# A recommender tower on one core: dot products in four stretches, two layer banks, a tenth table picked by TensorE

**Trace summary.** The page is one execution under the profiler, slowest core; times in us unless marked ns, Lnnn a source line. Parts: engine busy times, 40 slices in busy tenths (PEclk is TensorE's granted clock), DMA queues, the critical chain, the costliest instruction groups (busy, mean ns, idle before and its releaser), DMA issues.

```text
span 379.6 us, 13453 instructions
## 1 busy us (share of the span) xinstructions
PE 344.2 (91%) x6084; PEld 301.2 (79%) x6084; DVE 224.1 (59%) x195; ACT 170.8 (45%) x295; POOL 267.4 (70%) x284
## 2 busy tenths in 40 slices
PE   0766799999999999999999999999999999959947
PEld 0765688988888889888888889888888889738836
DVE  4799897966575848575565848475556756011010
ACT  3334424554543545364535445363544444624622
POOL 5777777777777777777777777777777777777300
PEclk9999999999999999999999999999999999969978
DMA  7987744333332353324332353325332332221100
GB/s 180 291 261 265 172 107 106 87 101 91 79 86 71 70 112 83 85 66 112 82 85 73 74 107 82 84 66 111 86 78 73 81 85 58 52 57 52 36 4 0
DMA packets 25453, 36.51 MB, mean 96 GB/s; under 512 B 8731, under 2 KB 19236, under 8 KB 25397
## 3 DMA queue, kind: packets, MB, share of 16 engines
q0 software_dynamic: 8960, 18.37, 19.4%
q1 hardware_dynamic: 15860, 16.13, 16.8%
q10 hardware_dynamic: 576, 1.16, 1.0%
HBM read 35.63 MB, written 0.01 MB: 94 GB/s over the span
## 4 chain that ended last, share of the span: by engine, by line
PE 86%; issue 4%; ACT 3%; DVE 2%; DMA 2%; POOL 2%; DVEq 0%; SPq 0%; ACTq 0%
PE pick L533 24%; PE pick L534 19%; PE layer L595 17%; PE dots L550 11%; PE turned L513 9%; PE pick L595 4%; POOL rows L225 2%; ACT packed L348 2%; PE layer L565 2%; DMA ids_of<-in_picked_ids 1%; DVE onehot L469 1%; DMA rows<-in_tbl,index 1%; PE numbers L565 1%; ACT pickedT L326 1%; DVE lo L478 1%
## 5 line engine op out<-in xcount | busy, mean ns | idle before, releaser
L225 POOL DMA_INDIRECT rows<-in_tbl,index x272 | 259.6, 954 | 85.4 <-issue 81.1
L469 DVE TENSOR_TENSOR onehot<-ids_of,numbers 128x1024 fp32r<-128x1024 int32 (+1 forms) x152 | 188.7, 1257 | 99.6 <-PE pick L534 94.7
L533 PE MATMUL pick<-onehot,hi 128*128 128x256 f32 x632 | 172.1, 306 | 20.0 <-DVE lo L478 10.7
L534 PE MATMUL pick<-onehot,lo 128*128 128x256 f32 x632 | 158.7, 285 | 0.0
L533 PEld LDWEIGHTS pick<-onehot,hi 128*128 128x128 f32 x632 | 121.7, 193 | 27.7 <-issue 10.0
L534 PEld LDWEIGHTS pick<-onehot,lo 128*128 128x128 f32 x632 | 122.3, 193 | 0.2
L326 ACT COPY pickedT<-pick 128x256 f32<-128x256 f32 x76 | 28.4, 374 | 77.4 <-PE pick L534 77.4
L313 ACT COPY eT<-turned 128x512 f32<-128x512 f32 (+2 forms) x80 | 49.4, 622 | 26.0 <-PE turned L513 25.1
L550 PEld LDWEIGHTS dots<-eT 128*27 128x27 f32 x4096 | 41.3, 105 | 21.3 <-issue 11.0
L550 PE MATMUL dots<-eT 128*27 128x27 f32 x4096 | 54.2, 191 | 2.8 <-issue 2.1
L513 PE MATMUL turned<-ident,rows 128*128 128x128 f32 x280 | 45.6, 281 | 3.8 <-DMA rows<-in_tbl,index 3.1
(11 more groups left out here) (30 smaller groups left out, 104.0 us busy)
## 6 DMA issues: line engine op xcount, KB each, us to landing
ids_of<-in_picked_ids SPq DMA_DIRECT2D x76, 128.0 KB
rows<-in_tbl,index POOLq DMA_INDIRECT x272
eT<-in_picked SPq DMA_DIRECT2D x4, 512.0 KB, 6.9
pickedT<-in_picked SPq DMA_DIRECT2D x2, 640.0 KB, 4.0
pickedT<-in_picked ACTq DMA_DIRECT2D x2, 512.0 KB, 5.8
pickedT<-in_picked SPq DMA_DIRECT2D x2, 512.0 KB, 7.4
w1s<-in_w SPq DMA_DIRECT2D x1, 768.0 KB
w2s<-in_w SPq DMA_DIRECT2D x1, 512.0 KB
```

Source lines behind the costliest of these rows:

```text
L225: pool.indirect_dma_start(rows[:, n % 2, a, :], None, all_tables[f], bass.IndirectOffsetOnAxis(ap=index[:, n, f:f + 1].bitcast(U32), axis= ...
L469: nc.vector.tensor_tensor(onehot[:, i % RING, 0:n, :], ids_of[:, at % ID_SLOTS, :].unsqueeze(1).to_broadcast([128, n, UNIT]), numbers[:, c ...
L533: nc.tensor.matmul(bank[:, 0:UNIT], hi[:, part], onehot[:, i % RING, c, :], start=first, stop=False)
L534: op = nc.tensor.matmul(bank[:, 0:UNIT], lo[:, part], onehot[:, i % RING, c, :], start=False, stop=last)
```

**Timings so far.**

- median of 3 runs: 383.66 us (380.88 to 384.28)
- profiled execution, its own time: 381.36 us
- its span, first to last instruction: 379.6 us
- mean granted TensorE clock: 0.982
- busy: PE / PEld / DVE / ACT / POOL: 344.2 / 301.2 / 224.1 / 170.8 / 267.4 us
- chain that ended last: PE 86%, waiting to issue 4%, ACT 3%, DVE 2%, DMA 2%, POOL 2%

**Computes.**

```python
e = stack([tbl_f[ids[:, f]] for f in range(27)], axis=1)     # 2048 x 27 x 128
dot = einsum('bnd,bmd->bnm', e, e)                            # 27 x 27 products per sample
z = dot.reshape(2048, -1)[:, tri]                             # 351 pairs i < j
h = concatenate([z, dense_ctx], axis=1)                       # 351 + 16 = 367
h = maximum(h @ W_top1 + b_top1, 0)                           # 367 -> 512
h = maximum(h @ W_top2 + b_top2, 0)                           # 512 -> 256
y = h @ W_top3                                                # 256 -> 1
```

**Modification.**

- `LAST_IN` is 1 to 7: the tenth table is picked for every unit but the first. 79 picks instead of 76, 274 gathers instead of 280.
- `RUNS` is 4: the dot products of a tile stand in 4 stretches of 32 samples' matmuls instead of 8 of 16. Each stretch is followed by the transposes of the next tile's group, then by two or three bunches of picks.
- Two banks `layer0`, `layer1` alternate over results and pair transposes of the loop (`RESULTS`, `wait_bank`); for that the two banks `turned` become one. In the end part the second is `pick[1]`.
- The output layer is split in four column groups: 8 matmuls of 64 columns instead of 2 of 256, with the output in partitions 0, 32, 64, 96; its wait, and that of the second layer, is taken term by term.
- Six bunches (3, 7, 11, 15, 19, 23) are made by ScalarE: |row - id| per chunk, then relu(1 - x).
- Tile 0 is transposed after the first nine picks, between those of unit 1.
- The order of tiles 14 and 15 is new: the first-layer results of the last whole trip stand between dot products of tile 15, and all gathered groups of tile 15 ahead of them.

```diff
-LAST_IN = (1, 3, 5, 7)
+LAST_IN = range(1, UNITS)
+BY_SCALAR = [3, 7, 11, 15, 19, 23]
-TURN_EARLY = 6
-RUNS = 8
+RUNS = 4
-SLOTS_BEFORE_LAST_RUN = 5
+SLOTS_BEFORE_LAST_RUN = 6
+def results_in(n):
+    u = n // 2 - 1
+    if n % 2:
+        return [(u, 2), (u, 3)] * (u >= 0) + [("pairs", n - 1)] + [(u, 4), (u, 5)] * (u >= 0)
+    return [(u - 1, 6)] * (u >= 1) + [("pairs", n - 1)] * (n < TILES - 2) + [(u, 0), (u, 1)] * (n < TILES - 2)
+RESULTS = [result for n in range(1, TILES - 1) for result in results_in(n)]
-        ys = sb("ys", [1, 2, UNIT])
-        turned = [pb(f"turned{k}") for k in range(2)]
+        ys = sb("ys", [128, 2, UNIT // GROUPS])
+        turned = pb("turned")
-        layer = pb("layer")
+        layer = [pb(f"layer{k}") for k in range(2)]
@@ ScalarE
+            def one_hots(i):
+                u, k, chunks = bunch(i)
+                n, at = len(chunks), i // BUNCHES
+                act.wait_ge(ids_loaded[at % ID_SLOTS], 16 * (at // ID_SLOTS + 1))
+                act.wait_ge(onehot_used, i - RING + 1)
+                for c, chunk in enumerate(chunks):
+                    op = nc.scalar.activation(onehot[:, i % RING, c, :], ids_of[:, at % ID_SLOTS, :], ACT.Abs,
+                                              bias=row_of[:, chunk:chunk + 1], scale=-1.0)
+                op.then_inc(distance_ready, 1)
+                act.wait_ge(distance_ready, made_by_scalar(i + 1))
+                nc.scalar.activation(onehot[:, i % RING, 0:n, :], onehot[:, i % RING, 0:n, :].bitcast(F32), ACT.Relu,
+                                     bias=1.0, scale=-1.0).then_inc(onehot_by_scalar, 1)
@@ ScalarE, the nine first picks
                 if k + 2 < NP:
                     split_high(k + 2)
+                if BUNCHES * (k + 1) + 1 in BY_SCALAR:
+                    one_hots(BUNCHES * (k + 1) + 1)
                 copy_picks(BUNCHES)
@@ TensorE, dense_layer, output layer
-                    terms = [(w3s[:, c:c + 1], h2[:, c, 0:n]) for c in range(H2C)]
+                    each = n // GROUPS
+                    for c in range(H2C):
+                        pe.wait_ge(layer_copied, MLP * trip + H1C + c + 1)
+                        for g in range(GROUPS):
+                            op = nc.tensor.matmul(bank[g * GROUP:g * GROUP + 1, 0:each], w3s[:, c:c + 1],
+                                                  h2[:, c, g * each:(g + 1) * each], start=c == 0, stop=c == H2C - 1,
+                                                  tile_position=(0, g * GROUP))
@@ TensorE, start of the loop
+                dot_products(n - 1, 0)
                 turn_rows(n, 0)
-                dot_products(n - 1, 0)
                 picks(b[0])
-                dot_products(n - 1, 1)
                 picks(b[1])
-                dot_products(n - 1, 2)
+                dot_products(n - 1, 1)
+                turn_rows(n, 1)
```

More of the change, by code:

```diff
@@ L31, with made_by_scalar @@
 RING = 3
+BY_SCALAR = [3, 7, 11, 15, 19, 23]
 ID_SLOTS = 4
 RAW = 4
-TURN_EARLY = 6
 SLOTS = 10
-SKIPPED = 7
-RUNS = 8
+SKIPPED = 5
+RUNS = 4
 RUN = HALF * 2 // RUNS
-SLOTS_BEFORE_LAST_RUN = 5
+SLOTS_BEFORE_LAST_RUN = 6
+def made_by_scalar(count):
+    return sum(1 for i in BY_SCALAR if i < count)
 def bunches_in(n):
@@ L197, in zT_columns, with turned_bank @@
             return slice(t0 % ZT_TILES * TILE, (t0 % ZT_TILES + t1 - t0) * TILE)
+        def turned_bank(n, j):
+            return pick[1] if n >= TILES - 2 and (NB * (n - TILES + 2) + j) % 2 else turned
         def layer_place(trip, m):
             t0, t1 = TRIPS[trip]
-            bank = layer if trip < ROTATING else [layer, pick[0], pick[1]][(MLP * (trip - ROTATING) + m) % 3]
+            bank = (layer[RESULTS.index((trip, m)) % 2] if trip < ROTATING
+                    else [layer[0], layer[1], pick[0]][(MLP * (trip - ROTATING) + m) % 3])
             return bank, (t1 - t0) * TILE
-        def results_before(n):
-            return max(0, MLP * ((n + 1) // 2 - 1) + (H1C if n % 2 == 0 else 0))
         def pairs_bank(n):
-            return layer if n < TILES - 3 else numbers
+            return layer[RESULTS.index(("pairs", n)) % 2] if n < TILES - 3 else numbers
         all_tables = tables | {PICKED[-1]: picked_tables[-1].rearrange("p (c d) -> (p c) d", d=DIM)}
@@ L369, in copy_layer @@
                         act.wait_ge(y_stored[trip % 2], 16 * (trip // 2))
-                    op = nc.scalar.copy(ys[:, trip % 2, 0:n], bank[0:1, 0:n])
+                    op = nc.scalar.copy(ys[:, trip % 2, 0:n // GROUPS], bank[:, 0:n // GROUPS])
                 op.then_inc(layer_copied, 1)
@@ L553, in dot_products, with wait_bank @@
                 op.then_inc(dots_filled, 1)
+            def wait_bank(result):
+                e = RESULTS.index(result)
+                if e >= 2:
+                    kind, at = RESULTS[e - 2]
+                    if kind == "pairs":
+                        pe.wait_ge(zT_copied, at + 1)
+                    else:
+                        pe.wait_ge(layer_copied, MLP * kind + at + 1)
             def turn_pairs(n):
@@ L687, in _ @@
-            for run in range(RUNS // 2, RUNS):
-                dot_products(n + 1, run)
+            dense_layer(WHOLE, 1)
+            dot_products(n + 1, 0)
+            dense_layer(WHOLE, 2)
+            dot_products(n + 1, 1)
+            dot_products(n + 1, 2)
+            dense_layer(WHOLE, 3)
+            dot_products(n + 1, 3)
+            dense_layer(WHOLE, 4)
+            dense_layer(WHOLE, 5)
             turn_pairs(n + 1)
+            dense_layer(WHOLE, 6)
             for m in range(MLP):
```

194 lines of the change are left out of this document (94 added, 100 removed).

**Estimate beforehand.** POOL's gathers, PE's backlog and the tail were taken to set the end: span 379.6 less 7.5 (POOL), 3.2 (backlog), 2.4 (tail's last part), plus 0.3 (its first), is 366.8; with 1.8 around it 368.6, forecast 369, range 365 to 377.

**After the run.** The kernel now needs 2.4% less time.

| | before | changed |
|---|---|---|
| median, us | 382.95 (380.88 to 384.28, 4 runs) | 372.23 (372.05 to 372.50, 4 runs) |
| ratio, 95% | | 0.9758 (0.9721 to 0.9795) |
| profiled execution, span | 379.6 | 370.7 (its own time 372.5) |
| gathers, last one starts | 280, 354.49 | 274, 348.83 |
| loop entered, left | 57.45, 326.44 | 54.68, 317.75 |

The change takes 2.4% off, 10.7 us. The forecast of 369.0 is 3.2 us low, and its range of 365 to 377 holds the time.

A forecast was written before the change was run, and what follows sets the result against it.

The forecast's parts named there:

- Gathers: On POOL, 280 gathers become 274 at 1.25 us each: 7.5 us less, the last one starting at 347.0.
- POOL sets the end: Main case, 65%: POOL's gathers fix the end and PE keeps up; its own range is 366 to 372 us.
- without a single pause: Claim that POOL gathers every 1.25 us, running flat out from 3.2 to 355.4 us in the kernel before.
- Start: First nine picks: ScalarE's bunches let the loop be entered 4 us earlier, near 53.5 instead of 57.5; ends 0 and -6.
- Loop: PE's loop work changes by -4.9 us in sum, ends -8 and +8; PE leaves the loop at 317.
- Tile 14 and between: PE idles before tile 14's rows, 5 us or more, then needs 17.2 us and is ready before tile 15's last rows.
- Tail: Behind the last rows: 8.3 us from last transpose to pair transpose, then 9.0 us to the end at full clock.
- to spare: PE reaches tile 15's last rows at 346.5, before they come at 349.5: 3.0 us of margin.
- PE starves: Rival, 5%: PE waits for instructions as twice as many dot products come at once; 0.57 us per double stretch gives 390.
- Only the gathers count: Rival, 12%: the new end does no better than the old, only the gathers' 7.5 us remain: 374 to 376 us.
- the backlog: PE transposes the last gathered rows 3.2 us late in the kernel before; forecast to go entirely.
- PE stays behind: Rival, 13%: double stretches cost 0.90, the start gives nothing, the pair transpose waits; PE leaves at 325 to 334: 369 to 377.

The follow-up runs named there:

- old_units: Changed kernel with the tenth table picked for units 1, 3, 5, 7 only, so 280 gathers again: 378.28 us.
- vec_all_units: Changed kernel with all bunches made by VectorE and the tenth table picked for unit 0 too, 272 gathers: 369.88 us.
- changed_again: The changed kernel run once more without edits, in the third batch: 373.43 us, ratio 0.9788 to the kernel before.
- seven_stretches: Changed kernel with RUNS = 8 and the loop's dot products in seven stretches instead of four, end part as changed: 372.81 us.
- vec_all_early: Changed kernel, all bunches by VectorE, tenth table picked for all units, tile 0's first group transposed after the eighth pick: 369.64 us.
- vec_spread: Changed kernel, all bunches by VectorE, one first-layer result between any two of tile 15's four stretches of dot products: 370.06 us.
- quarter_lo: Changed kernel with all bunches made by VectorE and each `lo` subtraction cut in four: 369.64 us.
- vec_tail_fill: Changed kernel, all bunches by VectorE, trip 7's results 1 and 2 ahead of tile 15's last rows, 3 ahead of its dot products: 370.01 us.
- before_new_units: Kernel before with only the tenth table picked for units 1 to 7: 384.9 us, ratio 1.0077.

**Why the prediction was right, and where it was 3 us off.**

**Gathers, and that POOL sets the end: right.** old_units moves the end by 5 to 6 us with the six gathers, and PE's loop may end 5 us later without cost (vec_all_units). The step was 1.25 us, but the last gather started at 348.83, not 347.0. The 1.8 us are POOL's meetings with `lo` (4.5 us of delay instead of 2.6) to within 0.1; the gather of 13.48 shows one in the trace of before already, so that POOL gathers "without a single pause" was not quite so, and I had looked at steps far from the first picks only. That it was 1.8 us in this trace and 2.7 in changed_again is chance of phase.

**Start: wrong in its worth.** The loop is entered 2.8 us earlier, not 4. How much of it is ScalarE's is not settled: two pairs give 0.7 and 2.5, the four traces with its bunches enter the loop at 52.6 to 54.7, and four with the same start without them at 55.2 to 57.9. My price for a bunch was right (2.8), and a rate of 6.2 us per two tables was bettered in the middle; what I left out is the chain at either end of the picks. And I left out POOL: the edit costs more than it gives, by 1.6 and 3.3 us in two comparisons, because it brings more gathers under a `lo`.

**Loop: right in sum.** It is 5.9 us shorter against 4.9, with the output layer at -3.1 against -3.3. The terms do not come out one by one. The double stretches saved 3 to 4 us against seven places, and the step from eight places to seven, with the transposes directly behind the dot products, was not run alone. The transposes' column fell by 5.2 us where I had 0.8, but each column holds the change-over to the next kind of work, so that this is the order's and not theirs alone. That the sum came out so near is in part luck.

**Tile 14 and between: right.** PE idles 5.6 us for tile 14's rows, where 5 or more was the mark. From tile 14's first dot products at 331.14 PE was done at 348.56, 17.4 us of work against 17.2, and then waited for rows, as said.

**Tail: the step that failed.** From the last transpose to the pair transpose I had 8.3 us; it took 10.57. I had subtracted the 1.55 us in which PE waits for instructions as if they went with the old order, and had added three layer results at 0.75 each, the price at full clock. Neither came out. The table takes the same stretch in four traces; a layer result is counted from its start to the next record:

| us | sum | three layer results | wait for instructions | rest |
|---|---|---|---|---|
| forecast | 8.3 | 2.25 | 0 | 6.05 |
| changed | 10.57 | 3.59 | 1.23 | 5.75 |
| seven_stretches | 9.03 | 2.50 | 1.00 | 5.53 |
| old_units | 9.38 | 3.43 | 0.12 | 5.83 |
| vec_all_early | 10.73 | 2.69 | 2.40 | 5.64 |

The rest is what I had, less 0.2 to 0.5. The layer results cost 1.2 to 1.3 us more than forecast where the clock falls to half behind the last rows (changed and old_units: one result takes 1.58 us), and 0.3 to 0.4 more where it stays full (seven_stretches and vec_all_early: 0.76 to 0.97 each). In the changed kernel PE waits 1.49 and 0.58 us for rows just before, which it did not before the change: 2.1 of the 3.0 us "to spare" came as idle time. Such a wait does not always bring the half clock: seven_stretches waits 1.04 and 0.53 us there and keeps its clock. What decides it is not shown.

The wait for instructions is between 0 and 2.7 us in the traces with about this order (0.04 in vec_spread, 2.71 in quarter_lo), more where the clock is full (1.00 to 2.71) than where it is at half (0.04 to 1.23). With nothing between the stretches they still take 4.7 us in vec_tail_fill, 2.33 of it in one wait. That PE's instructions arrive too slowly there, so that faster work waits longer, is my reading of "issue" in these rows; what limits their arrival stays open. The part behind the pair transpose was right, 8.84 us against 9.0, and at full clock.

In the sum: 366.8, plus 1.8 for POOL, plus 2.3 for the tail, less 0.2, is 370.7, the span measured.

**The rivals.** "PE starves" is true in the tail at 1 to 2 us; in the loop it is 0.6 us in the changed kernel's trace and 1.6 in changed_again's, nowhere near 0.57 a stretch. "Only the gathers count" had 374 to 376: the time is below, the backlog is gone, and by before_new_units the gathers alone make the kernel 0.8% slower. "PE stays behind" did not happen here; before_new_units shows what it looks like.

**What to carry to other kernels.**

When one engine sets the end and another is as full, take work off both or gain nothing: here the gathers alone lost 0.8%, together with room on PE they won 5 to 6 us. Work moved to an idle engine inside a chain of waits pays by the chain, not by its busy time, and it shifts when the other engines meet. A wait named "issue" is not gone because the order changes; carry it in the sum as a range, here 0 to 2.7 us. Where a gain becomes idle time in front of new work, price that work at half clock too.

**What the runs showed of the hardware.**

An indirect gather of 128 rows from POOL takes 0.945 us. It takes up to 1.05 us more when it starts during a VectorE subtraction with both operands in SBUF: 0.82 us from the end of the one to the end of the other. Where the two start within 0.03 us the gather takes 0.94 and the subtraction 1.28 instead of 1.22. Of the dot products, 32 records of 27 columns over column groups took 0.35 us on average in the kernel before and 64 took 0.80 in the changed one, waits included; 231 in a row took 2.2 us and were followed by 2.33 us without instructions.
